# Which engine masks the attention scores: a new table of units for TensorE and VectorE

## The chip, the cores and the metric

The kernel runs on one core of one Trainium2 chip. The metric is the device time of one execution in microseconds (us). The kernel before was run three times: 866.65, 869.31 and 870.62 us, median 869.31 us.

## What is computed

Eight graphs (B = 8) of 1024 nodes with 128 features each, and an integer adjacency matrix of 1024 x 1024 for each. Two layers follow one another: attention with 8 heads of 16 channels over the neighbours, then a graph attention layer with one head. Each has a residual and a layer norm.

```python
q, k, v = (x @ W for W in (Wq, Wk, Wv))            # split into 8 heads of 16
s = einsum('bhqd,bhkd->bhqk', q, k) / 4
s = where(adj[:, None] > 0, s, -1e9)
x = layernorm(x + (softmax(s) @ v) @ Wo + bo)

h = einsum('bsf,of->bso', x, W)
e = leaky_relu((h @ a1)[:, :, None] + (h @ a2)[:, None, :], 0.2)
x = layernorm(x + softmax(where(adj > 0, e, -9e15)) @ h)
```

## The kernel before

**Units.** The scores of one batch (one graph) are made in 64 units, `unit_at` (L87): a unit is 128 keys by 512 queries for two heads, so a tile of 128 x 1024 numbers. For each unit, TensorE multiplies the stacked keys and queries into a PSUM slot (L444, two matmuls), ScalarE takes the exponential from PSUM into a buffer `weights` in SBUF (L645), and the entries without an edge are removed. After two such units, TensorE multiplies both by the values into the accumulator `acc` (`context`, L458, L476); it does so five to six units later (`CONTEXT_AFTER`).

**Masks.** The string `MASKED_BY` (L28) has one letter for each of the 64 units of a batch, the same for every batch. `s`: VectorE multiplies the exponentials in SBUF by the mask, in place (L858). `m`: TensorE adds a large negative number to the scores in PSUM before the exponential (L446 to L455): two matmuls of 128 rows where the unit's number is odd (L455), eight of 32 rows where it is even (L453). `d`: ScalarE writes the exponential back to PSUM, and VectorE multiplies from PSUM into SBUF, so that VectorE, not ScalarE, gives the slot free (`released`, L294). VectorE's masks are also waited for by `context` (L465).

**Slots.** There are three PSUM slots, and `ring_plan` (L94) hands them out in turn to the units and to all other PSUM work of a batch ("jobs"), in the order of TensorE's program. So each use waits until the use three places ahead of it has been read. This gives the pairs that are spoken of below: `out6` takes the slot of `ctx0`; unit 22 that of `q`; unit 25 that of `k`; unit 30 that of `x1T`; `h0` that of `cc`.

**Jobs.** Four hand-written tables (`SP_AT`, `PE_AT`, `ACT_AT`, `DVE_AT`, and `POOL_AT` for GpSimd) say behind which unit an engine does which job, and for which batch (offset 1: the next batch, -1 and -2: the ones before). Every engine works strictly in its own order. In the first half of a batch (units 0 to 31) TensorE has the eight matmul groups `out0` to `out7` of the second layer of the batch two back (L522, L523), the transposes `ctx0`, `ctx1`, `ctxT`, the projection `wo`, and `q`, `k`, `cc` of the next batch. VectorE divides `ctx0` and `ctx1` (L914, L915), reads `out0` to `out7` (L949, L950), adds the residual (L941), does the layer norm's statistics and scaling (L920, L926, L929, L934; the root between them is GpSimd's, L795), splits `q` and `k` (jobs `q0`, `k0`, L902) and takes a maximum for `cc` (L966), which ScalarE needs for `negshift` (L686). In the second half VectorE makes the eight `atts` (L875) of the second layer.

```python
    16: [("wo", -1), ("out5", -2), ("stats1", -1)], 17: [("aggr1", -1)],
    18: [("stats3", -2), ("q0", 1)], 21: [("k0", 1), ("norm1", -1)], 25: [("aggr3", -2)],
    26: [("stats2", -2)], 27: [("cc", 1)], 32: [("xsum", 1)], 34: [("aggr2", -2), ("keep0", -1), ("keep1", -1)],
```

The loops are unrolled. The first batch has no jobs of batches before it, and the last none of a batch after it; behind the last unit stands a tail of some 70 us with the rest of both layers.

Of the kernel before, what the change touches and what calls it, by code (L numbers as in the profile page):

```python
# [24 lines left out]
UNITS = 64  # L25
PAIRED = 12

MASKED_BY = ("ssss" "sssm" "ssss" "ssss"  # L28
             "ssmm" "msms" "ssmm" "mssm"
             "sssm" "smsm" "sssm" "ssmm"  # L30
             "mssm" "ssdm" "mssm" "sssm")

SP_AT = {
    2: [("xT", 1)], 16: [("raw5", 0)], 17: [("raw6", 0)], 19: [("raw7", 0)],
# [73 lines left out]
def masked_count(b, u):  # L108

    return b * (UNITS - MASKED_BY.count("m")) + u + 1 - MASKED_BY[:u + 1].count("m")  # L110


def build_fast(nc, sems, needed, x, xT, adjT, Wq, Wk, Wv, Wo, bo, W, a, out):
# [29 lines left out]
    with ExitStack() as ctx:  # L143
# [143 lines left out]
        def free_for(name, me, u=0):  # L287

            was = holder[name, me, u]
            if was is None:  # L290
                return exp_done, 0
            return released(*was)

        def released(job, b, n):  # L294

            if job != "unit":
                return taken[job], b + 1
            if MASKED_BY[n] == "d":
                return masked, masked_count(b, n)
# [129 lines left out]
        def _(pe):  # L429
            kw = dict(start=True, stop=True)  # L430

            def unit(b, u):
# [7 lines left out]
                pe.wait_ge(*free_for("unit", b, u))  # L440
                by_pe = MASKED_BY[u] == "m"
                for j in range(2):
# [15 lines left out]
            def context(b, n):  # L458

                c, t, p = unit_at(2 * n)  # L460
                g = p // 2
                by = MASKED_BY[2 * n:2 * n + 2]
                if "m" in by:
# [170 lines left out]
        def _(act):  # L634
            def exp_unit(b, u):
                ps = slot_of("unit", b, u)
                act.wait_ge(full["unit"], b * UNITS + u + 1)
                if MASKED_BY[u] == "d":
                    to = ps[:]
# [197 lines left out]
        def _(dve):  # L837
# [8 lines left out]
            def mask_unit(b, u):  # L846
# [3 lines left out]
                dve.wait_ge(exp_done, b * UNITS + u + 1)  # L850
                if MASKED_BY[u] == "s":
                    at = to
# [930 lines left out]
```

## Time and profile before

| what | us |
|---|---|
| median of three runs | 869.31 |
| the profiled execution: its own time | 870.11 |
| its span in the trace | 868.1 |
| TensorE (PE) busy | 780.8, 90% |
| VectorE (DVE) busy | 675.6, 78% |
| ScalarE (ACT) busy | 663.8, 76% |
| GpSimd (POOL) busy | 132.3, 15% |
| start of unit 0's exponential, batches 1 to 8 | 32.0, 113.6, 206.0, 307.4, 407.2, 508.7, 608.5, 709.9 |

The page gives busy time of each engine as a share of the span. Batches three to seven take 99.8 to 101.5 us each and repeat one pattern; the rows shown further down are of the fourth, which begins at 307.4. The span of the trace and the execution's own time differ by 2.0 us, which lie around the span.

### The profile page before, as it was taken

Reading aid. Unit: us, or ns where it says so; the run is one execution under the profiler, and the core shown is the slowest. Engines: PE = TensorE matmul, PEld = TensorE weight load, DVE = VectorE, ACT = ScalarE, POOL = GpSimd, SP = SyncE. Lnnn points to the kernel's source line nnn. Section 1 sums busy time; section 2 is a strip of 40 time slices with the busy share of each in tenths; the row PEclk is TensorE's granted clock in tenths of the full one; section 3 lists DMA queues with packets and bytes.
Section 4 is the critical chain, followed back from the end, with each engine's and each line's share of the span. In section 5 each row is a group of like instructions: output and inputs, shape, how many; then the busy total and the mean of one; then the engine's idle time right before and its main releaser. Section 6 shows DMA issues by size and latency. Waiting matters only on the chain.

```text
span 868.1 us, 15485 instructions
## 1 busy us (share of the span) xinstructions
PE 780.8 (90%) x5760; PEld 332.9 (38%) x5760; DVE 675.6 (78%) x1092; ACT 663.8 (76%) x798; POOL 132.3 (15%) x93
## 2 busy tenths in 40 slices
PE   6478988989989999799989999899998999999982
PEld 4021232324622255224542256222652246322862
DVE  3366777798768987699768997799776998789484
ACT  4489998888769976898678986898777986897020
POOL 4000100030002120032001220131100320131050
PEclk9599999999999999999999999999999999999997
DMA  5545323421235123342335123351323422101001
GB/s 167 119 164 127 51 97 133 116 46 50 98 115 106 32 85 103 107 90 62 110 102 124 21 85 115 118 100 38 109 76 117 77 65 82 50 1 50 2 5 47
DMA packets 41938, 73.01 MB, mean 84 GB/s; under 512 B 3073, under 2 KB 20226, under 8 KB 41858
## 3 DMA queue, kind: packets, MB, share of 16 engines
q1 hardware_dynamic: 41858, 71.97, 30.3%
q8 instruction: 47, 0.77, 0.4%
q14 instruction: 33, 0.27, 0.1%
HBM read 55.05 MB, written 16.91 MB: 83 GB/s over the span
## 4 chain that ended last, share of the span: by engine, by line
PE 65%; ACT 12%; issue 11%; DVE 11%; POOL 0%; ACTq 0%; DVEq 0%; POOLq 0%
PE acc L476 18%; PE slot L522 12%; PE slot L444 11%; ACT weights L645 6%; PE slot L455 5%; DVE weights L858 4%; PE slot L533 3%; PE slot L453 2%; DVE atts L902 2%; PE slot L571 2%; PE slot L593 2%; DVE atts L875 2%; PE slot L561 2%; PE slot L547 2%; ACT atts L680 1%
## 5 line engine op out<-in xcount | busy, mean ns | idle before, releaser
L645 ACT ACTIVATE weights<-slot 128x1024 f32<-128x1024 f32 x504 | 489.0, 1037 | 84.7 <-PE slot L444 45.7
L858 DVE SCALAR_TENSOR_TENSOR weights<-mask,weights 128x1024 f32<-128x1024 bf16 x336 | 404.2, 1244 | 59.0 <-ACT weights L645 46.5
L476 PE MATMUL acc<-weights,vst 128*17 128x512 f32 x2048 | 272.9, 606 | 4.6 <-DVE weights L858 4.6
L444 PE MATMUL slot<-qst,kst 49*128 49x512 f16 x1024 | 187.1, 390 | 55.0 <-DVE atts L902 22.8
L444 PEld LDWEIGHTS slot<-qst,kst 49*128 49x128 f16 x1024 | 43.6, 93 | 303.9 <-ACT weights L645 145.0
L522 PEld LDWEIGHTS slot<-hst,atts 128*128 128x128 f32 x896 | 104.3, 191 | 27.1 <-issue 21.9
L522 PE MATMUL slot<-hst,atts 128*128 128x129 f32 x896 | 113.8, 280 | 0.0
L795 POOL TENSOR_TENSOR rstd<-vareps,exponent 128x4 f32<-128x4 f32 (+1 forms) x24 | 38.7, 1613 | 468.5 <-DVE vareps L929 468.5
L875 DVE SCALAR_TENSOR_TENSOR atts<-turn,hst,mask 128x1024 f32<-128x1024 f32 x64 | 80.8, 1286 | 2.5 <-ACT turn L732 2.2
L653 ACT ACTIVATE mask<-raw,cutoff 128x1024 bf16<-128x1024 int32 x64 | 73.9, 1154 | 0.0
L476 PEld LDWEIGHTS acc<-weights,vst 128*17 128x17 f32 x2048 | 39.4, 96 | 75.7 <-issue 41.3
L455 PE MATMUL slot<-mask,same 128*128 128x512 bf16 x208 | 65.5, 398 | 0.0
L814 POOL TENSOR_TENSOR x_sb<-x_sb,bo_all 128x1024 f32<-128x1024 f32 x8 | 36.9, 4613 | 187.0 <-DMA x_sb<-in_x 186.9
L902 DVE SCALAR_TENSOR_TENSOR atts<-slot,atts 128x1024 f16<-128x1024 f32 x16 | 19.6, 1224 | 40.8 <-ACT atts L680 34.1
L949 DVE RECIPROCAL rout<-slot 128x1 f32<-128x1 f32 x62 | 10.2, 165 | 46.4 <-PE slot L523 44.8
L453 PE MATMUL slot<-mask,same 128*32 128x512 bf16 x512 | 39.4, 384 | 0.6 <-ACT mask L653 0.6
L679 ACT ACTIVATE atts<-slot 128x1024 f16<-128x1024 f32 x16 | 16.5, 1030 | 21.8 <-PE slot L533 21.8
L661 ACT ACTIVATE ctxT<-acc,vbias 128x512 f32<-128x512 f32 x32 | 23.0, 718 | 6.0 <-PE acc L476 6.0
L708 ACT ACTIVATE turn<-slot 128x1024 f32<-128x1024 f32 x8 | 8.2, 1025 | 22.2 <-PE slot L577 22.2
L966 DVE TENSOR_REDUCE widest<-slot 64x1 f32<-64x1024 f32 x8 | 9.7, 1217 | 19.5 <-issue 10.7
L950 DVE SCALAR_TENSOR_TENSOR x<-slot,rout,x 128x128 f32<-128x128 f32 x62 | 21.7, 351 | 2.2
L706 ACT ACTIVATE turn<-slot 128x1024 f32<-128x1024 f32 x8 | 8.2, 1024 | 19.3 <-PE slot L567 19.3
(128 smaller groups left out, 638.2 us busy)
## 6 DMA issues: line engine op xcount, KB each, us to landing
raw<-in_adjT SPq DMA_DIRECT2D x64, 512.0 KB, 3.5
q_scratch<-atts SPq DMA_DIRECT2D x24, 256.0 KB
k_scratch<-atts SPq DMA_DIRECT2D x24, 256.0 KB
qst<-q_scratch SPq DMA_DIRECT2D x16, 384.0 KB
kst<-k_scratch SPq DMA_DIRECT2D x16, 384.0 KB
xT_sb<-in_xT SPq DMA_DIRECT2D x8, 512.0 KB, 4.6
x_sb<-in_x SPq DMA_DIRECT2D x8, 512.0 KB, 4.3
out<-x SPq DMA_DIRECT2D x16, 256.0 KB, 2.5
```

The lines of the kernel that those rows point to most:

```text
L444: mm = pe.matmul(ps[:, j * HALF:(j + 1) * HALF], kst[b % 2][rows, p, t * 128:(t + 1) * 128], qst[b % 2][rows, p, cols], start=True, stop=n ...
L453: mm = pe.matmul(ps[rows, to], same[:, rows], masks[b % 2][:, t, cols], start=False, stop=True)
L455: mm = pe.matmul(ps[:, to], same[:], masks[b % 2][:, t, cols], start=False, stop=True)
L476: mm = pe.matmul(acc[VW * i:VW * i + HD + 1, bank], vst[b % 2][:, t, g * HG + i], weights_of(b, 2 * n + i // 2)[:, i % 2 * HALF:i % 2 * HA ...
L522: pe.matmul(to, att_of(j, k), hst[:, j, 1:D + 2], start=(j == 0), stop=False)
L645: act.activation(to, ps[:], ACT.Exp, scale=SCALE / GROWN ** 2).then_inc(exp_done, 1)
L653: act.activation(masks[b % 2][:, t], raw[m][:], ACT.Relu, bias=cutoff[:], scale=-BIG).then_inc(masks_made, 1)
L795: pool.tensor_tensor(rstd[i][:, tt], vareps[i][:, tt], exponent[:, tt], ALU.pow).then_inc(rstd_made[k], 1)
L814: pool.tensor_tensor(x_sb[:], x_sb[:], bo_all[:].unsqueeze(1).to_broadcast([128, T, D]), ALU.add).then_inc(xb_made, 1)
L858: dve.scalar_tensor_tensor(out=to.rearrange("p (j n) -> p j n", j=2), in0=masks[b % 2][:, t, c * HALF:(c + 1) * HALF].unsqueeze(1).to_broa ...
L875: dve.scalar_tensor_tensor(out=atts[:, :, j, :], in0=fi_all[:].rearrange("p (q n) -> p q n", q=4), scalar=hst[:, j, 0:1], in1=masks[b % 2] ...
L902: dve.scalar_tensor_tensor(out=parts[s][1], in0=slot_of(name, b)[:], scalar=GROWN, in1=parts[s][0], op0=ALU.mult, op1=ALU.subtract).then_i ...
```

## The change

Only the string of letters changes. Counted out by position:

- first half, from TensorE to VectorE (`m` to `s`): units 7, 18, 19, 20, 22, 26, 27, 28; from VectorE to TensorE: unit 23. Unit 31 stays on TensorE. So TensorE masks two units there where it masked nine.
- second half, from VectorE to TensorE (`s` to `m`): units 34, 53, 62; unit 54 goes from `d` to `s`. TensorE masks fifteen there where it masked twelve.
- in all, TensorE masks 17 units of a batch (before: 21), VectorE 47 (before: 43, one of them from PSUM).

```diff
-MASKED_BY = ("ssss" "sssm" "ssss" "ssss"
-             "ssmm" "msms" "ssmm" "mssm"
-             "sssm" "smsm" "sssm" "ssmm"
-             "mssm" "ssdm" "mssm" "sssm")
+MASKED_BY = ("ssss" "ssss" "ssss" "ssss"
+             "ssss" "sssm" "ssss" "sssm"
+             "ssmm" "smsm" "sssm" "ssmm"
+             "mssm" "smsm" "mssm" "ssmm")
```

Where this moves instructions on VectorE, at three places of one batch in the middle of the program. L858 is a mask; `x2` and the like count equal instructions. First, units 2 to 9, with the reads of `out7`, `out4` (L949, L950) and the division of `ctx0` (L914, L915). Before:

```order
L858 SCALAR_TENSOR_TENSOR weights<-mask,weights 128x1024 x4
L949 RECIPROCAL rout<-slot 128x1
L950 SCALAR_TENSOR_TENSOR x_1<-slot,rout,x_1 128x128
L858 SCALAR_TENSOR_TENSOR weights<-mask,weights 128x1024
L914 RECIPROCAL rden<-slot 128x32
L915 TENSOR_TENSOR turn<-slot,rden 128x512
L858 SCALAR_TENSOR_TENSOR weights<-mask,weights 128x1024 x2
L949 RECIPROCAL rout<-slot 128x1
L950 SCALAR_TENSOR_TENSOR x_1<-slot,rout,x_1 128x128
```

Now:

```order
L858 SCALAR_TENSOR_TENSOR weights<-mask,weights 128x1024 x4
L949 RECIPROCAL rout<-slot 128x1
L950 SCALAR_TENSOR_TENSOR x_1<-slot,rout,x_1 128x128
L858 SCALAR_TENSOR_TENSOR weights<-mask,weights 128x1024 x2
L914 RECIPROCAL rden<-slot 128x32
L915 TENSOR_TENSOR turn<-slot,rden 128x512
L858 SCALAR_TENSOR_TENSOR weights<-mask,weights 128x1024 x2
L949 RECIPROCAL rout<-slot 128x1
L950 SCALAR_TENSOR_TENSOR x_1<-slot,rout,x_1 128x128
```

Two masks, no longer one, stand between the read of `out4` and the division of `ctx0`.

Second, units 17 to 21: from the end of the first layer norm's statistics (L929) over the second's (L920) to the splits of `q` and `k` (L902) and the scaling (L934). Before:

```order
L929 TENSOR_SCALAR vareps<-meanvar 128x8
L920 BN_STATS stats<-x_1 128x6 x4
L902 SCALAR_TENSOR_TENSOR atts<-slot,atts 128x1024
L858 SCALAR_TENSOR_TENSOR weights<-mask,weights 128x1024
L902 SCALAR_TENSOR_TENSOR atts<-slot,atts 128x1024
L934 TENSOR_SCALAR x_0<-x_sb,meanvar,rstd 128x128 x8
```

Now:

```order
L929 TENSOR_SCALAR vareps<-meanvar 128x8
L858 SCALAR_TENSOR_TENSOR weights<-mask,weights 128x1024
L920 BN_STATS stats<-x_1 128x6 x4
L902 SCALAR_TENSOR_TENSOR atts<-slot,atts 128x1024
L858 SCALAR_TENSOR_TENSOR weights<-mask,weights 128x1024 x3
L902 SCALAR_TENSOR_TENSOR atts<-slot,atts 128x1024
L934 TENSOR_SCALAR x_0<-x_sb,meanvar,rstd 128x128 x8
```

One mask (unit 18) has come ahead of `q0`, and two (units 19 and 20) between `q0` and `k0`.

Third, from that scaling to the maximum for `cc` (L966) and the masks behind it. Before:

```order
L934 TENSOR_SCALAR x_0<-x_sb,meanvar,rstd 128x128 x8
L858 SCALAR_TENSOR_TENSOR weights<-mask,weights 128x1024 x3
L924 MEMSET carrier 128x1
L926 BN_AGGR meanvar<-stats 128x2 x4
L929 TENSOR_SCALAR vareps<-meanvar 128x4
L920 BN_STATS stats<-x_1 128x6 x4
L966 TENSOR_REDUCE widest<-slot 64x1
L967 TENSOR_SCALAR negkmax<-widest 8x1
L969 SCALAR_TENSOR_TENSOR worst<-widest,negkmax 8x1
L858 SCALAR_TENSOR_TENSOR weights<-mask,weights 128x1024 x3
```

Now:

```order
L934 TENSOR_SCALAR x_0<-x_sb,meanvar,rstd 128x128 x8
L858 SCALAR_TENSOR_TENSOR weights<-mask,weights 128x1024 x3
L924 MEMSET carrier 128x1
L926 BN_AGGR meanvar<-stats 128x2 x4
L929 TENSOR_SCALAR vareps<-meanvar 128x4
L858 SCALAR_TENSOR_TENSOR weights<-mask,weights 128x1024
L920 BN_STATS stats<-x_1 128x6 x4
L858 SCALAR_TENSOR_TENSOR weights<-mask,weights 128x1024
L966 TENSOR_REDUCE widest<-slot 64x1
L967 TENSOR_SCALAR negkmax<-widest 8x1
L969 SCALAR_TENSOR_TENSOR worst<-widest,negkmax 8x1
L858 SCALAR_TENSOR_TENSOR weights<-mask,weights 128x1024 x4
```

Between the scaling and `cc` there are now five masks (units 22, 24, 25, 26, 27), not three (23, 24, 25), and behind it four, not three.

## Rows read from the trace of the kernel before

**Rows 1.** Windows; columns: stretch and length, busy by engine, PEclk, DMA share, GB/s.

```profile
78.80:113.60 34.80, 34.29 (x256) 8.99 (x256) 25.41 (x22) 33.33 (x40) 2.36 (x1) 1.00 0.42 77
206.00:267.80 61.80, 57.61 (x441) 28.89 (x441) 43.61 (x89) 45.75 (x51) 2.65 (x2) 0.97 0.29 94
307.40:367.60 60.20, 56.01 (x441) 28.61 (x440) 44.88 (x90) 45.75 (x51) 5.55 (x3) 1.00 0.31 101
367.60:407.20 39.60, 38.11 (x276) 11.55 (x275) 38.87 (x46) 37.13 (x51) 10.67 (x7) 1.00 0.34 75
709.90:761.90 52.00, 51.27 (x423) 26.22 (x421) 41.21 (x89) 40.78 (x46) 5.55 (x3) 1.00 0.22 67
```

**Rows 2.** Timeline of TensorE, later half of the fourth batch (start us, us busy, what).

```profile
389.56 0.39 PE L444 MATMUL slot<-qst,kst 49*128 49x512 f16 x2
...
390.74 1.05 PE L476 MATMUL acc<-weights,vst 128*17 128x512 f32 x8
391.73 0.61 PE L444 MATMUL slot<-qst,kst 49*128 49x512 f16 x4
392.26 1.05 PE L476 MATMUL acc<-weights,vst 128*17 128x512 f32 x8
...
394.43 0.61 PE L453 MATMUL slot<-mask,same 128*32 128x512 bf16 x8
394.87 1.03 PE L476 MATMUL acc<-weights,vst 128*17 128x512 f32 x8
396.64 0.61 PE L444 MATMUL slot<-qst,kst 49*128 49x512 f16 x4 [0.74 <-DVE weights L858]
...
401.29 1.05 PE L476 MATMUL acc<-weights,vst 128*17 128x512 f32 x8 [0.35 <-DVE weights L858]
```

**Rows 3.** Timeline of VectorE, units 2 to 8 of the fourth batch.

```profile
313.42 4.62 DVE L858 SCALAR_TENSOR_TENSOR weights<-mask,weights 128x1024 f32<-128x1024 bf16 x4
317.96 0.16 DVE L949 RECIPROCAL rout<-slot 128x1 f32<-128x1 f32 x1
...
318.42 1.21 DVE L858 SCALAR_TENSOR_TENSOR weights<-mask,weights 128x1024 f32<-128x1024 bf16 x1
319.55 0.35 DVE L914 RECIPROCAL rden<-slot 128x32 f32<-128x32 f32 x1
319.94 0.69 DVE L915 TENSOR_TENSOR turn<-slot,rden 128x512 f32<-128x512 f32 x1
321.97 1.22 DVE L858 SCALAR_TENSOR_TENSOR weights<-mask,weights 128x1024 f32<-128x1024 bf16 x1 [1.33 <-ACT mask L653]
```

**Rows 4.** Timeline of TensorE, job `out6` of the same batch.

```profile
321.07 2.05 PE L522 MATMUL slot<-hst,atts 128*128 128x129 f32 x16
```

**Rows 5.** Timeline of VectorE, jobs `q0`, `k0` and `cc` of the same batch.

```profile
347.90 1.22 DVE L902 SCALAR_TENSOR_TENSOR atts<-slot,atts 128x1024 f16<-128x1024 f32 x1 [1.35 <-issue]
...
354.95 1.23 DVE L902 SCALAR_TENSOR_TENSOR atts<-slot,atts 128x1024 f16<-128x1024 f32 x1 [3.05 <-ACT atts L680]
...
364.21 1.22 DVE L966 TENSOR_REDUCE widest<-slot 64x1 f32<-64x1024 f32 x1 [1.19 <-issue]
```

**Rows 6.** Timeline of TensorE, what waits for those three jobs.

```profile
349.18 0.39 PE L444 MATMUL slot<-qst,kst 49*128 49x512 f16 x2 [1.40 <-DVE atts L902]
...
356.24 0.60 PE L444 MATMUL slot<-qst,kst 49*128 49x512 f16 x4 [1.83 <-DVE atts L902]
...
366.84 1.16 PE L585 MATMUL slot<-wh,turn 128*128 128x130 f32 x8 [0.57 <-ACT negshift L686]
```

**Rows 7.** Timeline of ScalarE, units 7 and 8 of the first batch.

```profile
40.81 1.94 ACT L645 ACTIVATE weights<-slot 128x1024 f32<-128x1024 f32 x2 [1.30 <-PE slot L455]
```

**Rows 8.** Timeline of GpSimd and VectorE where both work, two places.

```profile
345.75 1.64 POOL L795 TENSOR_TENSOR rstd<-vareps,exponent 128x8 f32<-128x8 f32 x1 [35.46 <-DVE vareps L929]
...
404.89 5.23 POOL L814 TENSOR_TENSOR x_sb<-x_sb,bo_all 128x1024 f32<-128x1024 f32 x1 [18.58 <-DMA x_sb<-in_x]
...
409.37 2.96 DVE L858 SCALAR_TENSOR_TENSOR weights<-mask,weights 128x1024 f32<-128x1024 bf16 x2
```

## The prediction

> **What bounds the kernel now.** I read the windows by half batch first, then the timelines of the engines at the places where the change moves a mask. In the windows of the fourth batch the reader is to see two different halves [rows 1]. The first half takes 60.20 us; PE is busy for 56.01 of them and VectorE for 44.88. The second takes 39.60 us; PE is busy for 38.11, VectorE for 38.87 and ScalarE for 37.13, so that three engines are full at once. By shares alone the change looks right: it takes masks off PE where VectorE has 15 us to spare, and off VectorE where it has 0.7. But VectorE works in strict order, and some of its jobs give a PSUM slot free that PE waits for. What counts is whether a new mask stands ahead of such a job while VectorE has no idle time there.
>
> **Prices.** VectorE's mask costs 4.62/4 = 1.16 us in a row of four [rows 3]. PE's, on an odd unit: from the unit's matmul to the context behind the next unit it is 390.74 - 389.56 = 1.18 us with a mask, and 392.26 - 391.73 = 0.53 without one [rows 2], so 0.65. On an even unit, from the mask's first matmul to the next group: 394.87 - 394.43 = 0.44 [rows 2]; I use 0.44 too where a job follows an odd unit.
>
> **Unit 7.** VectorE runs without a gap from 313.42 to the end of `ctx0`'s division at 319.94 + 0.69 = 320.63 [rows 3]. `out6` needs the slot of `ctx0` and starts at 321.07, without an idle entry, right behind PE's other work [rows 4]. So the slack is 0.44 us. The new mask of 1.16 goes ahead of the division: it ends at 321.79, and `out6` starts some 0.06 later (as unit 22 does behind `q0`, which ends at 347.90 + 1.22 and lets PE go at 349.18 [rows 5, 6]), at 321.85. That is 0.78 later than before, and the 0.44 that PE saves on unit 7 is spent in this wait. PE shows no idle time from there to `wo`, so the loss stays. VectorE makes it good itself: it has 1.33 idle behind [rows 3]. Batches three to eight have `out6` at this place: 6 x 0.78 = **+4.7**. Batch two has no `out` jobs and ScalarE ahead; I count it below.
>
> **Units 18 to 28.** PE saves two masks ahead of `q`, 0.88 us, so `q0` could start 0.88 earlier. But VectorE has 1.35 idle ahead of it [rows 5], and the mask of unit 18 takes 1.16 of that: `q0` comes 1.35 - 1.16 = 0.19 earlier, and no more. Unit 22 waits for it, 1.40 us in the trace [rows 6], so of 0.88 saved 0.69 turns into wait. Unit 20's mask goes the same way; unit 22's (0.44) counts, since `k` follows. The masks of 19 and 20 take 2.32 of the 3.05 us that VectorE idles ahead of `k0` [rows 5] and of the 1.55 ahead of unit 21's mask, so `k0` comes 0.19 + 0.44 = 0.63 earlier. Then five masks, not three, stand between the scaling and `cc`: +2.32. VectorE's idle time ahead of `cc` was 1.19 [rows 5], and it started 0.63 earlier: `cc` is 2.32 - 1.19 - 0.63 = 0.50 late. ScalarE waits for `cc`, and `h0` for ScalarE: PE idled 0.57 for that already [rows 6]. So everything that PE saved on units 18 to 28 ends in a longer wait ahead of `h0`, and half a microsecond more. Batches three to seven: 5 x 0.50 = **+2.5**. The mask that unit 23 gains lies in front of the 1.83 us that unit 25 waits for `k0` [rows 6]: nothing; without that wait it would cost 0.65. Bounds for this part: if VectorE kept its old distance, PE would gain what `k0` and `x1T` let through, about 1.1 a batch; if the four masks behind `cc` (one more) made contexts wait too, up to 1.16 more.
>
> **Second half.** PE takes three masks more: 0.44 + 0.65 + 0.44 = +1.53. Against it stand two waits of PE on VectorE: 0.74, where unit 57 waits for the slot of unit 54 (`d`), and 0.35 for a context [rows 2]. With unit 54 on `s` ScalarE frees the slot, and VectorE has three masks (3.5 us) less: both go. -1.09, net +0.44. VectorE's relief of 3.5 us is worth nothing more: PE would be busy 39.64 of the old 39.60. Batches three to eight: 6 x 0.44 = **+2.7**. The first batch's second half is PE's almost alone, 34.29 of 34.80, with VectorE at 25.41 [rows 1]: 1.53 less some 0.2 for the slot of unit 54, **+1.3**.
>
> **The odd batches.** Batch one, first half: ScalarE sets the pace, and waits 1.30 us for unit 7's mask on PE [rows 7]; I take it that 1.0 of that goes, and 0.6 ahead of `k`: **-1.6** (between 0 and -2.5). Batch two: as the others, but with idle time ahead of `cc` and no `out` jobs; +0.44 from its second half and little else: **+0.5**. Batch eight, first half: PE 51.27 of 52.00, VectorE 41.21 [rows 1]; no `q`, `k`, `cc`. PE saves 7 masks, 3 us, but VectorE gets 7 x 1.16 = 8.1 on 41.21, and the scaling of the layer norm, which PE's `x1T` needs, stands behind four of them. Between 0 and +1.8: I take **+0.9**.
>
> **Sum.** 4.7 + 2.5 + 2.7 + 1.3 - 1.6 + 0.5 + 0.9 = +11.0 us on the profiled execution, 870.1 to 881.1. Its time is 0.8 above the median shown, so the median would go from 869.3 to **880.3 us**.
>
> **A rule that speaks against the change.** In the trace two masks that run beside GpSimd's addition (404.89 to 410.12) take 2.96 us, where two take 2.32 elsewhere [rows 8, 3]. The mask of unit 18 is now issued right where GpSimd's root begins (345.75, 1.64 us [rows 8]), both released by the same instruction. The Trainium skill ("SBUF — State Buffer", on the shared port pair) says that a VectorE operation with two inputs in SBUF and a GpSimd operation that reads SBUF exclude each other, and that the one issued first runs to its end. By that rule, the trace agrees. I take the order as the rows have it: VectorE is free at once, GpSimd began 0.08 behind it, so GpSimd waits, which costs nothing, since the scaling comes 10 us later. If GpSimd were first, the mask would end 1.6 later, `q0` and all behind it too.
>
> **The rivals.** (1) *Faster.* VectorE's queue is not as tight at `ctx0` as the rows say, for instance because PE's earlier start lets the masks of units 2 to 6 run earlier too; then PE keeps 0.44 at unit 7 and 1.1 from `k0` and `x1T`, and pays 0.44 in the second half: -1.1 a batch, 7 batches, -8, and -1.6 in the first: about 860. It decides from 0.44 us of slack at `ctx0`. For it: PE's 90% against VectorE's 78%. Against it: VectorE's row of four masks has no gap. (2) *No difference.* The delay at unit 7 is there, but is taken up again in the waits for `q0` and `k0` (1.40 and 1.83), which would then shrink, and `cc` is not late: 4.7 and 2.5 less, with most of the second half's 2.7 hidden likewise: about 871. Against it: `q0` itself hangs on PE's order. (3) *GpSimd first* at unit 18: 1.5 more in six batches, 889. (4) *Half clock.* Two windows of the same work differ, 61.80 at a mean granted clock of 0.97 and 60.20 at 1.00 [rows 1]: in batches three, five and seven PE fell to 1.2 GHz once behind the wait for `k0`, 1.6 us each. The change makes PE's waits ahead of units 22 and 25 longer by about 1.1 and 0.8, so batches four and six may fall too: with the sum +3 to +5, 885; if all three vanish, 875.
>
> **How the numbers follow.** The forecast has 0.58, rival 1 0.14, rival 2 0.15, rival 3 0.06, rival 4 0.07. The bounds of the parts (first batch, `cc`, eighth batch, second half) make the forecast's own range 873 to 889. To leave out no more than 2 in 10 the range reaches down over rival 2 and half of rival 1, to 862, and up to 890. A measurement of this kernel can tell 0.5%, 4.3 us, from nothing: slower than 873.6 is most of the forecast and rivals 3 and 4, 0.69; faster than 865.0 is rival 1, 0.14; between them 0.17.
>
> **What would show it.** Right: in each middle batch an idle entry of 0.7 to 1.3 us ahead of `out6`, released by VectorE's division (none now); a longer wait at unit 22 than 1.40; no VectorE idle time ahead of `cc`, and more than 0.57 ahead of `h0`; no wait on L858 in the second half, PE at 99% of it, its length near 40. Wrong: a first half shorter than 60.2 us in batches four and six, or a second half shorter than 39.

## The result, and the profile after

The changed kernel took 880.53 us (median of 4 runs, 877.18 to 884.85); the kernel before took 869.96 beside it (4 runs, 866.65 to 870.86). The ratio is 1.0138, 95% interval 1.0103 to 1.0173: slower by 1.4%. The profiled execution has a span of 879.2 us, 11.1 more than before.

The windows of the changed kernel, for the same stretches of work as [rows 1]:

```profile
78.70:114.30 35.60, 35.39 (x274) 9.57 (x274) 22.90 (x20) 33.47 (x39) 2.66 (x1) 1.00 0.41 75
206.90:269.70 62.80, 55.18 (x397) 27.49 (x396) 49.97 (x95) 45.67 (x50) 4.48 (x2) 0.97 0.29 93
309.30:372.20 62.90, 55.28 (x397) 27.61 (x396) 50.04 (x95) 45.79 (x50) 5.82 (x3) 0.97 0.31 97
372.20:411.80 39.60, 39.22 (x294) 12.27 (x293) 37.09 (x44) 37.49 (x52) 8.37 (x7) 1.00 0.35 76
719.20:772.50 53.30, 49.01 (x371) 24.67 (x369) 44.63 (x92) 40.83 (x45) 5.79 (x3) 0.97 0.21 65
```

In a middle batch the first half takes 62.80 to 62.90 us; before it was 60.20 at a mean granted clock of 1.00, or 61.80 at 0.97 [rows 1]. Now all five middle batches show 0.97. PE is busy for less (55.28, before 56.01) and VectorE for more (50.04, before 44.88), as the table of letters says. The second half is what it was: 39.60. VectorE fell from 38.87 to 37.09 there, PE rose from 38.11 to 39.22.

Measured from unit 0's exponential to unit 32's, and on to the next unit 0, the span splits as follows:

| stretch | before, us | after, us | difference |
|---|---|---|---|
| up to the first exponential | 32.0 | 33.7 | +1.7 |
| batch 1, halves | 46.87, 34.76 | 45.03, 35.61 | -1.8, +0.9 |
| batch 2, halves | 51.22, 41.17 | 51.06, 41.46 | -0.2, +0.3 |
| batches 3 to 7, first halves, sum | 305.8 | 314.4 | +8.6 |
| batches 3 to 7, second halves, sum | 198.1 | 197.9 | -0.2 |
| batch 8, halves | 51.95, 36.16 | 53.30, 37.18 | +1.4, +1.0 |
| tail | 70.1 | 69.5 | -0.6 |

The first row is no effect of the change: none of its instructions lie there, and in the runs below the first exponential began anywhere from 31.5 to 33.9 us.

**Unit 7.** Timeline of PE, then of VectorE, in the fourth batch of the changed kernel; they answer to [rows 4] and [rows 3]:

```profile
322.32 0.39 PE L444 MATMUL slot<-qst,kst 49*128 49x512 f16 x2
323.78 2.05 PE L522 MATMUL slot<-hst,atts 128*128 128x129 f32 x16 [1.07 <-DVE turn L915]
```

```profile
320.11 0.35 DVE L950 SCALAR_TENSOR_TENSOR x<-slot,rout,x 128x128 f32<-128x128 f32 x1
320.38 2.35 DVE L858 SCALAR_TENSOR_TENSOR weights<-mask,weights 128x1024 f32<-128x1024 bf16 x2
322.65 0.35 DVE L914 RECIPROCAL rden<-slot 128x32 f32<-128x32 f32 x1
323.03 0.69 DVE L915 TENSOR_TENSOR turn<-slot,rden 128x512 f32<-128x512 f32 x1
```

The two masks (320.38, x2) now stand ahead of the division, which ends at 323.03 + 0.69 = 323.72. `out6` starts 0.06 us later, at 323.78, after 1.07 us of idle time that was not there.

**Units 18 to 32.** Timeline of VectorE, then PE, then GpSimd, same batch; they answer to [rows 5], [rows 6] and [rows 8]:

```profile
348.29 1.22 DVE L858 SCALAR_TENSOR_TENSOR weights<-mask,weights 128x1024 f32<-128x1024 bf16 x1
349.43 0.86 DVE L920 BATCH_NORM_STATS2 stats<-x 128x6 f32<-128x128 f32 x4
350.33 1.22 DVE L902 SCALAR_TENSOR_TENSOR atts<-slot,atts 128x1024 f16<-128x1024 f32 x1
...
358.55 1.22 DVE L902 SCALAR_TENSOR_TENSOR atts<-slot,atts 128x1024 f16<-128x1024 f32 x1 [3.60 <-issue]
...
367.68 1.23 DVE L858 SCALAR_TENSOR_TENSOR weights<-mask,weights 128x1024 f32<-128x1024 bf16 x1
368.82 1.21 DVE L966 TENSOR_REDUCE widest<-slot 64x1 f32<-64x1024 f32 x1
```

```profile
351.61 0.40 PE L444 MATMUL slot<-qst,kst 49*128 49x512 f16 x2 [2.30 <-DVE atts L902]
351.93 1.91 PE L476 MATMUL acc<-weights,vst 128*17 128x512 f32 x8
353.77 2.71 PE L533 MATMUL slot<-xT_sb,wk 128*128 128x512 f32 x4
...
359.83 0.60 PE L444 MATMUL slot<-qst,kst 49*128 49x512 f16 x4 [1.18 <-DVE atts L902]
...
371.45 1.16 PE L585 MATMUL slot<-wh,turn 128*128 128x130 f32 x8 [1.43 <-ACT negshift L686]
```

```profile
348.46 2.55 POOL L795 TENSOR_TENSOR rstd<-vareps,exponent 128x8 f32<-128x8 f32 x1 [37.82 <-DVE vareps L929]
```

VectorE had 1.35 us idle ahead of `q0` and 1.19 ahead of `cc`. Both are gone: each operation begins where the one before ends. Ahead of unit 22 PE waits 2.30 us (before 1.40), ahead of `h0` 1.43 (before 0.57). The context behind unit 22 takes 1.91 us for its eight rows where others take 1.05, and `k` 2.71 for 1.98: PE's granted clock has fallen from 2.4 to 1.2 GHz behind the wait (a "fall" from here on). Before, it fell only behind the wait at unit 25, in three of the five middle batches. That wait is shorter now, 1.18 us (before 1.83): unit 23's mask, which PE has gained, stands in front of it and takes 0.65. GpSimd's root took 2.55 us, before 1.64: the mask of unit 18 began at 348.29, ahead of it, and GpSimd had to wait.

**Second half.** PE's timeline of the changed kernel where [rows 2] had 0.74 and 0.35 us of idle time:

```profile
400.23 1.03 PE L476 MATMUL acc<-weights,vst 128*17 128x512 f32 x8
401.20 0.61 PE L444 MATMUL slot<-qst,kst 49*128 49x512 f16 x4
...
404.88 0.61 PE L444 MATMUL slot<-qst,kst 49*128 49x512 f16 x4
405.42 0.62 PE L453 MATMUL slot<-mask,same 128*32 128x512 bf16 x8
405.86 1.03 PE L476 MATMUL acc<-weights,vst 128*17 128x512 f32 x8
```

Unit 57 (401.20) answers to 396.64 there, the context ahead of `v` (405.86) to 401.29. Neither has an idle entry now. From unit 34 to the job `fi` (L593), before and then after:

```profile
368.65 0.39 PE L444 MATMUL slot<-qst,kst 49*128 49x512 f16 x2 [0.33 <-ACT weights L645]
...
370.88 1.98 PE L593 MATMUL slot<-turn,uwide 128*128 128x512 f32 x4
```

```profile
373.26 0.39 PE L444 MATMUL slot<-qst,kst 49*128 49x512 f16 x2 [0.33 <-ACT weights L645]
...
375.75 1.88 PE L593 MATMUL slot<-turn,uwide 128*128 128x512 f32 x4
```

### The profile page after: what moved, and what is told of

Its sections match the earlier page's. It is cut to its first block, busy times and chain, and to the rows that moved or that the text cites. A ratio compares the mean times of both kernels' runs of the same rounds, so it can differ in the third digit from the quotient of the medians.

```text
span 879.2 us, 15117 instructions
## 1 busy us (share of the span) xinstructions
PE 775.5 (88%) x5552; PEld 327.5 (37%) x5552; DVE 705.2 (80%) x1124; ACT 666.1 (76%) x798; POOL 118.1 (13%) x93
## 4 chain that ended last, share of the span: by engine, by line
PE 62%; DVE 15%; issue 12%; ACT 9%; POOL 1%; DVEq 0%; ACTq 0%; POOLq 0%
PE acc L476 18%; PE slot L444 11%; PE slot L522 11%; DVE weights L858 7%; ACT weights L645 5%; PE slot L455 5%; PE slot L533 4%; PE slot L453 2%; DVE x L934 2%; PE slot L547 2%; PE slot L593 2%; PE slot L571 2%; DVE stats L920 1%; DVE atts L902 1%; PE slot L561 1%
## 5 line engine op out<-in xcount | busy, mean ns | idle before, releaser
L645 ACT ACTIVATE weights<-slot 128x1024 f32<-128x1024 f32 x512 | 497.2, 1036 | 82.7 <-PE slot L444 70.0
L858 DVE SCALAR_TENSOR_TENSOR weights<-mask,weights 128x1024 f32<-128x1024 bf16 x376 | 444.7, 1224 | 44.3 <-ACT weights L645 43.1
L476 PE MATMUL acc<-weights,vst 128*17 128x512 f32 x2048 | 277.2, 615 | 6.0 <-DVE weights L858 5.8
L522 PEld LDWEIGHTS slot<-hst,atts 128*128 128x128 f32 x896 | 104.3, 191 | 33.9 <-issue 20.6
L795 POOL TENSOR_TENSOR rstd<-vareps,exponent 128x4 f32<-128x4 f32 (+1 forms) x24 | 50.6, 2108 | 476.0 <-DVE vareps L929 476.0
L949 DVE RECIPROCAL rout<-slot 128x1 f32<-128x1 f32 x62 | 10.3, 166 | 66.8 <-PE slot L523 65.1
L455 PE MATMUL slot<-mask,same 128*128 128x512 bf16 x192 | 58.1, 384 | 0.0
L814 POOL TENSOR_TENSOR x_sb<-x_sb,bo_all 128x1024 f32<-128x1024 f32 x8 | 27.6, 3444 | 200.1 <-DMA x_sb<-in_x 200.1
L902 DVE SCALAR_TENSOR_TENSOR atts<-slot,atts 128x1024 f16<-128x1024 f32 x16 | 19.6, 1224 | 34.4 <-issue 18.0
L585 PE MATMUL slot<-wh,turn 128*128 128x130 f32 x128 | 17.7, 281 | 7.8 <-ACT negshift L686 7.7
L453 PE MATMUL slot<-mask,same 128*32 128x512 bf16 x320 | 24.6, 384 | 0.0
L950 DVE SCALAR_TENSOR_TENSOR x<-slot,rout,x 128x128 f32<-128x128 f32 x62 | 21.7, 351 | 2.2
L706 ACT ACTIVATE turn<-slot 128x1024 f32<-128x1024 f32 x8 | 8.2, 1025 | 18.9 <-PE slot L567 18.9
L585 PEld LDWEIGHTS slot<-wh,turn 128*128 128x128 f32 x128 | 16.1, 190 | 16.2 <-ACT negshift L686 13.2
```

The source lines that it names most:

```text
L453: mm = pe.matmul(ps[rows, to], same[:, rows], masks[b % 2][:, t, cols], start=False, stop=True)
L455: mm = pe.matmul(ps[:, to], same[:], masks[b % 2][:, t, cols], start=False, stop=True)
L476: mm = pe.matmul(acc[VW * i:VW * i + HD + 1, bank], vst[b % 2][:, t, g * HG + i], weights_of(b, 2 * n + i // 2)[:, i % 2 * HALF:i % 2 * HA ...
L522: pe.matmul(to, att_of(j, k), hst[:, j, 1:D + 2], start=(j == 0), stop=False)
L585: mm = pe.matmul(ps[:, at:at + D + 2], x1T[:, u * 128:(u + 1) * 128], wh[:], **kw)
L645: act.activation(to, ps[:], ACT.Exp, scale=SCALE / GROWN ** 2).then_inc(exp_done, 1)
```

## The experiments

The first six runs tell the parts apart, the next three test the clock, the last two are versions. Ratios are to the kernel before on the same chip, with 95% intervals.

### Unit 7 alone

```diff
-MASKED_BY = ("ssss" "sssm" "ssss" "ssss"
+MASKED_BY = ("ssss" "ssss" "ssss" "ssss"
```

> The kernel before with unit 7 alone moved to VectorE. Slot theory (the division of ctx0 comes 1.16 us late and out6 waits for its slot): an idle entry of about 1.1 us ahead of out6 in batches three to eight, first halves 0.6 to 0.8 us longer, together +4 to +5 us less about 1 us in the first batch, so 872.5 to 874.5. Rival (VectorE has room in the first half, 44.9 of 60.2 us): no wait at out6, PE keeps 0.44 us a batch, 865 to 868. Clock theory (the loss is half clock alone): no change, 870.

874.28 us, ratio 1.0053 (1.0032 to 1.0074). Windows of two middle first halves, and the entry of `out6` in PE's timeline:

```profile
206.00:267.00 61.00, 55.75 (x440) 28.46 (x439) 44.69 (x90) 45.83 (x51) 2.65 (x2) 1.00 0.30 96
306.50:369.00 62.50, 57.25 (x438) 28.55 (x438) 45.90 (x91) 45.74 (x50) 5.62 (x3) 0.97 0.32 98
```

```profile
320.99 2.05 PE L522 MATMUL slot<-hst,atts 128*128 128x129 f32 x16 [1.07 <-DVE turn L915]
```

The same wait of 1.07 us; PE's other waits in the batch are as before. The first halves are 60.95 us where the clock stayed up and 62.54 where it fell, before 60.20 and 61.80: 0.75 more by either. The slot theory holds, with the size that the prediction gave (0.78); the rival, that VectorE has room, falls.

### Units 18 to 28 alone

```diff
-             "ssmm" "msms" "ssmm" "mssm"
+             "ssss" "sssm" "ssss" "sssm"
```

> The kernel before with units 18, 19, 20, 22, 26, 27, 28 moved to VectorE and unit 23 to TensorE, unit 7 and the second half as before. My sum in the prediction: +2.5 for cc and +0.9 in the last batch, no change of the clock: about 873. Clock theory (with the masks gone PE idles 2.30, not 1.40 us ahead of unit 22, and falls to 1.2 GHz there in every middle batch): 1.6 us more in batches four and six, all five middle first halves about 62.1, and the last batch slower by a context wait: 874 to 876. Rival (only unit 7 hurts): 866 to 869.

878.74 us, ratio 1.0105 (1.0085 to 1.0125): more than any of the expectations. All five middle first halves are 62.17 us and all have a fall of the clock behind unit 22's wait; against a first half of before with a fall (61.80) that is +0.37. Of the second halves, whose letters are as before, four are 39.99 (+0.36), and one has a fall behind the 1.44 us wait for `h0` and takes 40.64. The falls and the first halves are what the clock theory said; what went beyond it are above all the second halves. The last batch, which it also had slower, is +0.6 and +1.1 in its halves. The sum of PE's waits in `context` on VectorE's masks rose from 4.6 us to 10.6. So VectorE carries a debt over from the first half, that is, it comes out of it behind with its masks. In the full change, with three masks less in the second half, these halves are 39.58: there the debt is paid off.

### The second half alone

```diff
-             "sssm" "smsm" "sssm" "ssmm"
-             "mssm" "ssdm" "mssm" "sssm")
+             "ssmm" "smsm" "sssm" "ssmm"
+             "mssm" "smsm" "mssm" "ssmm")
```

> The kernel before with the second half of the new table alone (34, 53, 62 to TensorE, 54 from d to s). My sum in the prediction: second halves 0.44 us longer, and the first batch 1.3: 874. Theory now, from the trace of the change (second halves 39.58 against 39.62): middle batches unchanged, +0.9 in the first batch, +0.5 to +1 in the last: 871 to 872. Rival (VectorE at 98% is what bounds the second half): 3.5 us less on VectorE, 2 us or more a batch, 855.

869.85 us, ratio 1.0006 (0.9991 to 1.002). The window of a middle second half:

```profile
368.30:407.90 39.60, 39.21 (x294) 12.26 (x293) 36.13 (x43) 37.51 (x52) 8.46 (x7) 1.00 0.36 75
```

2.7 us less on VectorE, 1.1 more on PE, and the same 39.6. It neither gains (the rival) nor costs the 0.44 us of the prediction. The first batch's second half is 0.85 longer (35.61), as there PE is alone; the last batch's is 36.07, against 36.16 before.

### Unit 54 alone

```diff
-             "mssm" "ssdm" "mssm" "sssm")
+             "mssm" "sssm" "mssm" "sssm")
```

> The kernel before with one letter changed: unit 54 from d to s, so that ScalarE frees its slot. Slot theory: PE's wait of 0.74 us ahead of unit 57 goes, in seven or eight batches; VectorE's own price is the same (1.21 us from PSUM, 1.16 to 1.22 from SBUF), and some of it comes back as a context wait: 3 to 5.5 us less, 865 to 867. Rival (VectorE is the bound of the second half, and its load is unchanged): no difference, 870.

867.63 us, ratio 0.9991 (0.9978 to 1.0004): no difference, against my expectation. PE's timeline, then VectorE's, where the wait of 0.74 us had been followed by one of 0.35:

```profile
398.14 0.61 PE L444 MATMUL slot<-qst,kst 49*128 49x512 f16 x4
399.90 1.05 PE L476 MATMUL acc<-weights,vst 128*17 128x512 f32 x8 [1.16 <-ACT weights L645]
```

```profile
395.13 2.47 DVE L875 SCALAR_TENSOR_TENSOR atts<-turn,hst,mask 128x1024 f32<-128x1024 f32 x2
397.52 1.10 DVE L934 TENSOR_SCALAR x<-x,meanvar,rstd 128x128 f32<-128x128 f32 x4
398.55 2.34 DVE L858 SCALAR_TENSOR_TENSOR weights<-mask,weights 128x1024 f32<-128x1024 bf16 x2
```

The wait ahead of unit 57 is gone, and the context behind it waits 1.16 us, where the two waits were 1.09 before. The profile names ScalarE, but that had been busy without a pause; VectorE is what ends: its mask of 398.55 is done at about 399.7. With its load as before, VectorE sets the pace here, and the slot of unit 54 only chose where PE stands still.

### The division ahead of the mask

```diff
-    1: [("out7", -2)], 5: [("out4", -2)], 7: [("ctx0", -1)], 9: [("out6", -2), ("out3", -2)], 10: [("ctx1", -1)],
+    1: [("out7", -2)], 5: [("out4", -2)], 6: [("ctx0", -1)], 9: [("out6", -2), ("out3", -2)], 10: [("ctx1", -1)],
```

(changed kernel; unit 7's mask stays on VectorE.)

> The changed kernel with VectorE's job ctx0 listed behind unit 6, so that the division comes ahead of the mask of unit 7. Slot theory: the idle entry of 1.07 us ahead of out6 goes in six batches, and nothing else late takes its place: 6.4 us less, 873 to 875. Rival (PE's time is bounded by VectorE's total in the first half, 50 of 62.8 us): the wait comes back at a later job, and the time stays within 1 us of 880.

876.68 us, ratio 1.0086 (1.006 to 1.0111). Middle first halves are 60.14 us without a fall of the clock and 61.8 to 61.9 with one. The wait at `out6` is gone (sum of PE's waits there 6.4 us in the changed kernel, no entry here). The runs lie between 872.06 and 880.96, and the median is above the 873 to 875 that I expected; the profiled execution is the shortest of its kind, with a span of 870.1, 9.1 less than the changed kernel's. In that execution two of the five middle first halves are free of a fall, and one second half has one (41.17). The mean granted clock of the six runs goes with their times, from 0.966 in the two shortest to 0.957 in the longest, so more falls are the likely reason for the longer ones; only the shortest has a trace that shows them.

### Three jobs ahead of the masks

```diff
-16: [("wo", -1), ("out5", -2), ("stats1", -1)], 17: [("aggr1", -1)],
-    18: [("stats3", -2), ("q0", 1)], 21: [("k0", 1), ("norm1", -1)], 25: [("aggr3", -2)],
-    26: [("stats2", -2)], 27: [("cc", 1)],
+16: [("wo", -1), ("out5", -2), ("stats1", -1)], 17: [("aggr1", -1), ("q0", 1)],
+    18: [("stats3", -2)], 21: [("k0", 1), ("norm1", -1)], 25: [("aggr3", -2)],
+    26: [("cc", 1), ("stats2", -2)],
```

(changed kernel, with `ctx0` at 6 as well; the entries are cut out of their lines.)

> The changed kernel with three of VectorE's jobs listed earlier, so that none has a moved mask ahead of it: ctx0 behind unit 6, q0 behind aggr1 of unit 17, cc behind unit 26 and ahead of stats2. Slot theory: out6 waits no more (6.4 us), q0 comes 0.7 us and cc 1.3 us earlier, 1 to 2 us a batch: 862 to 868 if the falls of the clock stay, less if they go. Rival (the masks only move the wait on): 873 or more, as with ctx0 alone.

873.33 us, ratio 1.0054 (1.0031 to 1.0077), where the slot theory had 862 to 868. First halves fell to 58.3 us without and 60.0 with a fall of the clock, but second halves rose to 41.2 and 42.8. PE's timeline where the halves meet:

```profile
363.33 0.39 PE L444 MATMUL slot<-qst,kst 49*128 49x512 f16 x2
366.37 1.05 PE L476 MATMUL acc<-weights,vst 128*17 128x512 f32 x8 [2.65 <-DVE weights L858]
```

With `cc` ahead of `stats2` and of unit 27's mask, the context of units 26 and 27 waits 2.65 us for that mask. So the rival is right for `cc`: with five masks and `stats2` in this stretch VectorE is too late for one reader or the other.

### Filling the waits

```diff
-                for j in range(2):
+                for j in [0, 1] * (3 if u == 21 and b > 0 else 1):
```

(changed kernel, in `unit`: the same scores are written again over themselves.)

> The changed kernel with the two score matmuls of unit 21 issued three times over (the same result written again) in batches two to eight, so that 1.3 us of PE's wait ahead of unit 22 are filled with work that nobody waits for. Clock theory: PE does not fall to 1.2 GHz behind that wait, or in fewer batches; each fall less is 1.6 us, so up to 8 to 11 us less (six middle and last batches have one now): 870 to 878; the length of a first half without a fall is 61.3. Rival (the length of the wait has nothing to do with the falls): five or six falls as now, 880 to 881.

880.18 us, ratio 1.0124 (1.0099 to 1.0149), and the fall in all five middle batches. The two matmuls of a pair overlap, so the wait only went from 2.30 to 1.87 us, and 1.87 us was still followed by a fall each time. The next run used 9 in place of 3:

> The changed kernel with the two score matmuls of unit 21 issued nine times over (the same result) in batches two to eight: the two of a pair overlap, so each repetition fills 0.21 us and eight of them 1.7 of the 2.30 us that PE waits ahead of unit 22. Clock theory: the fall to 1.2 GHz behind that wait goes in some or all batches, and each that goes gives 1.6 us; all gone: 872. Rival (the falls do not hang on that wait): five or six falls, 880 to 881.

877.1 us, ratio 1.0067 (1.0043 to 1.0092). Windows of a first half and the second half behind it, then PE's timeline at the start of that second half:

```profile
408.40:469.70 61.30, 55.40 (x413) 27.92 (x412) 50.03 (x95) 45.81 (x50) 5.83 (x3) 1.00 0.31 99
469.70:510.90 41.20, 40.81 (x294) 12.41 (x294) 37.22 (x44) 37.85 (x51) 8.42 (x7) 0.96 0.33 72
```

```profile
468.99 1.16 PE L585 MATMUL slot<-wh,turn 128*128 128x130 f32 x8 [1.44 <-ACT negshift L686]
...
470.80 0.39 PE L444 MATMUL slot<-qst,kst 49*128 49x512 f16 x2 [0.33 <-ACT weights L645]
471.12 0.99 PE L453 MATMUL slot<-mask,same 128*32 128x512 bf16 x8
471.88 1.93 PE L476 MATMUL acc<-weights,vst 128*17 128x512 f32 x8
```

The wait ahead of unit 22 is 0.58 us, no middle first half has a fall any more, and all are 61.3 to 61.4 us. In three of the five middle batches the fall now comes in the second half, behind the 1.44 us that PE waits for ScalarE ahead of `h0`: the eight rows of a context take 1.93 us there, and the half 41.2. With unit 24 six times over too:

```diff
+                for j in [0, 1] * ({21: 9, 24: 6}.get(u, 1) if b > 0 else 1):
```

> As the run before, and the matmuls of unit 24 six times over as well, so that the 1.18 us ahead of unit 25 are filled too. Clock theory: no fall in batches three to seven, their first halves 61.2 to 61.3: 871 to 873. If the falls stay with both waits filled, something other than these waits brings them: 880.

873.32 us, ratio 1.0048 (1.0026 to 1.007): the changed kernel with more work on PE is 7 us faster. Two falls are left in the middle batches, both behind the wait for `h0`. The first halves are as long as in the run before (61.3 to 61.4), and none had a fall there either. So what this run gained over that one are falls behind the same wait for `h0`, two in place of three in the middle batches and none in place of one in batch two; that the second filler took them away is not shown.

### A version that beats both

The letters of the change but for units 26, 27, 28, which stay on TensorE, and `ctx0` and `q0` ahead of the masks:

```diff
-             "ssss" "sssm" "ssss" "sssm"
+             "ssss" "sssm" "ssmm" "mssm"
...
-7: [("ctx0", -1)]
+6: [("ctx0", -1)]
...
-17: [("aggr1", -1)],
-    18: [("stats3", -2), ("q0", 1)]
+17: [("aggr1", -1), ("q0", 1)],
+    18: [("stats3", -2)]
```

> A version built from the findings: the new table, but units 26, 27, 28 left on TensorE; VectorE's ctx0 behind unit 6 and q0 behind aggr1, so that no mask stands ahead of a job that frees a slot. Slot theory: middle first halves near 59 without a fall (60.2 before), second halves 39.6: 1.2 to 1.6 us less in six batches than before, 860 to 864. Rival (VectorE's load of 49 in some 58 us is too much and contexts wait, as 2.65 us with all three jobs moved): 869 or more.

862.94 us, ratio 0.9914 (0.9894 to 0.9935). Then `stats2` was put behind `cc`:

```diff
-    26: [("stats2", -2)], 27: [("cc", 1)]
+    27: [("cc", 1), ("stats2", -2)]
```

> The run before with VectorE's cc ahead of stats2 instead of behind it. Slot theory: cc 0.9 us earlier, and up to as much from each middle first half, if the masks behind stats2 make no context wait: 856 to 862. Rival: the context ahead of h0 waits instead, as with all three jobs moved: no faster than the run before.

861.38 us, ratio 0.9909 (0.9889 to 0.9928). The two can't be told apart, so the last step brought nothing that shows: first halves are 58.54 and 58.49 us where they have no fall. Three of the five middle first halves have one in either version, behind the wait ahead of unit 22, and take 60.1 to 60.2. Windows of a middle batch of the last version without a fall, and all the waits of PE from unit 21 to `h0` in it:

```profile
404.10:462.60 58.50, 54.68 (x415) 27.80 (x414) 46.96 (x92) 45.79 (x50) 3.99 (x3) 1.00 0.32 104
462.60:502.20 39.60, 39.21 (x294) 12.25 (x294) 37.04 (x44) 37.52 (x51) 8.56 (x7) 1.00 0.36 75
```

```profile
444.69 0.39 PE L444 MATMUL slot<-qst,kst 49*128 49x512 f16 x2 [1.72 <-DVE atts L902]
...
451.33 0.61 PE L444 MATMUL slot<-qst,kst 49*128 49x512 f16 x4 [1.18 <-DVE atts L902]
...
457.19 0.61 PE L444 MATMUL slot<-qst,kst 49*128 49x512 f16 x4 [0.40 <-ACT weights L645]
...
461.88 1.16 PE L585 MATMUL slot<-wh,turn 128*128 128x130 f32 x8 [0.52 <-ACT negshift L686]
```

The first half is 58.5 us, 1.7 less than before (60.1 against 61.8 with a fall), with VectorE at 46.96; the second is the same 39.6. The wait ahead of `h0` is back at 0.52.

## Why the prediction came out right, and where it did not

The time (880.3 predicted, 880.5 measured) and the sign were right, and so was the main mechanism, a mask ahead of a job that gives a slot free. That the time came out to 0.2 us is luck: some of the terms were wrong by 2 to 3 us, and made each other good.

- **Unit 7** (+4.7): right. Measured alone, 0.75 us a batch against 0.78, with the wait at the place named.
- **Units 18 to 28** (+2.5 for `cc`): the mechanism was right (no idle time ahead of `cc`, a longer wait for `h0`), the size somewhat too large: 0.37 a batch alone. Together the two parts make 61.28 - 60.20 = 1.08 us of a middle first half, taken without falls of the clock; the prediction had 0.78 + 0.50 = 1.28.
- **Clock**: this was rival 4, with a chance of 0.07, and the sum left it out. It came as that rival said, in the two middle batches that had been free of it: 2 x 1.6 = 3.2 us, the difference between 62.85 and 61.28 taken twice. It is the largest thing that the sum lacked. The rival had both waits grow, by 1.1 ahead of unit 22 and 0.8 ahead of unit 25. The first grew by 0.90, and the fall sits behind it; the second shrank by 0.65, as the prediction's own sentence on unit 23's mask implies. With units 18 to 28 alone changed all five falls are there; with unit 7 alone they are not.
- **Second half** (+2.7): the step that failed. It costs nothing in a middle batch (39.58 against 39.63). I had subtracted two waits from the price of three masks as if each could be read by itself. From the timelines: from unit 34 to `fi` PE takes 0.26 us more (375.75 - 373.26 against 370.88 - 368.65), not 0.44; `fi` used to start 0.58 us behind the start of unit 35's mask and now does so 0.44 behind it, so part of the new mask fits into time in which PE stood still; from `fi` to the context behind unit 56 (400.23, before 394.87), 0.49, not 0.65; from there to unit 57, 0.80 goes, and unit 62's mask is taken whole by the context wait that goes. 0.26 + 0.49 - 0.80 = -0.05. That nothing is gained by VectorE's relief was right; the reason given, that PE is full, is what the run of the second half alone shows (PE 39.21 of 39.60).
- **First batch** (-1.6 and +1.3): -1.8 and +0.9. **Second** (+0.5): +0.1.
- **Last batch** (+0.9, besides unit 7 and its second half): in all 1.4 + 1.0 = 2.4 us, against 0.78 + 0.9 + 0.44 = 2.1. PE's idle entries in it:

```profile
757.53 1.05 PE L476 MATMUL acc<-weights,vst 128*17 128x512 f32 x8 [0.16 <-DVE weights L858]
...
761.48 1.91 PE L476 MATMUL acc<-weights,vst 128*17 128x512 f32 x8 [1.47 <-DVE weights L858]
...
769.08 0.60 PE L444 MATMUL slot<-qst,kst 49*128 49x512 f16 x4 [0.81 <-ACT weights L645]
...
772.88 1.05 PE L476 MATMUL acc<-weights,vst 128*17 128x512 f32 x8 [1.04 <-DVE weights L858]
```

Three contexts wait for VectorE's masks, the kind of debt that the prediction gave for it. The runs of the parts tell where it comes from: in the last batch unit 7 alone brings +0.8 in the first half, units 18 to 28 alone +0.6 and +1.1, the second half alone -0.1. The clock falls here too now (the eight rows at 761.48 take 1.91 us), but at no cost that shows: in the runs with fillers this first half has no fall and takes the same 53.3 us.
- **GpSimd first** (rival 3) did not come: the mask began first, and GpSimd's root took 0.9 us longer, which nobody waits for. The Trainium skill ("SBUF — State Buffer", on the shared port pair) says that the first to be issued of two such operations keeps the other out until it is done; the rows agree, 2.55 us against 1.64.
- **Faster** (rival 1) failed at its condition, the slack at `ctx0`. **No difference** (rival 2) failed too: unit 7's delay is not taken up later, but stands in the length of the half.

The remaining 1.7 us of the profiled span lie ahead of the first unit and come with no cause in the change. So 3.2 and 1.7 us that I had not counted stand against what I had counted too high: 2.3 in the second halves (4.0 predicted, -0.2 + 1.0 + 0.9 measured), 1.0 for unit 7 and `cc` (5 x 0.20), and some 1.5 in batches one, two and eight and the tail.

## What to carry to other kernels

An engine with a quarter of its time free can still have none at the one place where another engine waits for it. Before moving work onto it, look at what its queue holds behind each new instruction, and whether that gives a buffer free; if so, put that job first, and only then the new work. Work that is taken off a busy engine brings time only if no wait for someone else stands behind it: here it turned into a longer wait, and that into half clock.

## What the runs showed of the hardware

- TensorE's clock is part of the price of a wait. With the masks of units 18 to 20 taken off PE the wait ahead of unit 22 grew from 1.40 to 2.30 us, and the granted clock fell from 2.4 to 1.2 GHz behind it in every middle batch, at 1.6 us each (62.85 against 61.28). Filling the wait with 1.7 us of useless matmuls took the fall away there, in all five middle batches. The Trainium skill ("TensorE: Matmul & The Clock Gate", on a second failure mode, the cycling through PSUM) tells of a kernel in which short idle times of TensorE between groups of matmuls came so often that the clock swung between its two levels. These runs agree that short waits, here of 1.4 to 2.3 us, can be followed by the slow clock.
- The length of a wait alone does not say whether the clock falls: with unit 7 alone changed, the same 1.83 us ahead of unit 25 was followed by a fall in batches four, five and six, and by none in three and seven. With the division ahead of the mask, the same 2.31 us ahead of unit 22 was followed by a fall in three middle batches and by none in two. In the middle batches a wait of 1.40 us ahead of unit 22 or of 1.18 us ahead of unit 25 was never followed by one, and 1.72 us ahead of unit 22 was in three of five. What decides stays open. Kernels with such waits also seem less steady: 872.06 to 880.96 us for one of the experiments, with a mean granted clock of 0.966 to 0.957.
- Ahead of the first unit the same code took from 31.5 to 33.9 us in the profiled runs of this case.
